# Graph attention with residual and layer norm: C12 of V ahead of the low parts of yT on VectorE, GpSimd's sums divided, the last norm by batch

**Profile.** The page is one execution under the profiler, slowest core; times in us unless marked ns, Lnnn a source line. Parts: engine busy times, 40 slices in busy tenths (PEclk is TensorE's granted clock), DMA queues, the critical chain, the costliest instruction groups (busy, mean ns, idle before and its releaser), DMA issues.

```text
span 916.2 us, 20077 instructions
## 1 busy us (share of the span) xinstructions
PE 853.6 (93%) x5824; PEld 816.2 (89%) x5824; DVE 764.7 (83%) x1850; ACT 638.1 (70%) x1690; POOL 669.9 (73%) x712
## 2 busy tenths in 40 slices
PE   7659999999999999999999999999999999999994
PEld 4659999999999999999999999999999999999983
DVE  6947888888888889888888988888898888888874
ACT  5526667767767876776777677677777767767666
POOL 6676887787788777778877777887777788777531
PEclk9789999999999999999999999999999999999997
DMA  5032434343343343344334334433433444343223
GB/s 206 29 104 81 145 127 131 124 127 120 125 143 126 122 130 120 121 131 143 126 113 139 120 112 140 143 126 104 147 121 103 149 134 135 103 147 124 79 78 114
DMA packets 54569, 112.52 MB, mean 123 GB/s; under 512 B 4240, under 2 KB 12432, under 8 KB 54416
## 3 DMA queue, kind: packets, MB, share of 16 engines
q1 hardware_dynamic: 54256, 111.69, 37.1%
q10 hardware_dynamic: 288, 0.52, 0.2%
HBM read 78.64 MB, written 33.55 MB: 122 GB/s over the span
## 4 chain that ended last, share of the span: by engine, by line
PE 71%; DVE 17%; issue 6%; ACT 2%; POOL 2%; DMA 1%; DVEq 0%; SPq 0%; ACTq 0%; POOLq 0%
PE bank L227 61%; PE bank L353 9%; DVE wy_lo L653 6%; DVE xo_lo L653 4%; DVE vt L656 3%; DVE yt L656 2%; DVE yt L698 1%; DMA wkt_raw<-in_wkt 1%; DVE masked L656 1%; ACT squares L516 1%; POOL xo_lo L919 1%; DMA raw<-in_xt 0%; ACT v_hi L480 0%; DVE masked L738 0%; DVE wkt_raw L849 0%
## 5 line engine op out<-in xcount | busy, mean ns | idle before, releaser
L227 PE MATMUL bank<-xo_hi,m_hi 128*128 128x256 f32 x896 | 253.9, 283 | 20.5 <-DVE m_lo L653 9.1
L227 PE MATMUL bank<-xo_hi,m_lo 128*128 128x256 f32 x896 | 253.6, 283 | 0.0
L227 PE MATMUL bank<-xo_lo,m_hi 128*128 128x256 f32 x896 | 253.5, 283 | 0.0
L227 PE MATMUL bank<-wy_hi,xo_hi 128*128 128x384 f32 x512 | 175.7, 343 | 26.4 <-DVE vt L656 26.1
L919 POOL TENSOR_TENSOR xo_lo<-raw,xo_hi 128x768 fp32r<-128x768 f32 (+1 forms) x124 | 187.7, 1514 | 5.1 <-ACT xo_hi L413 4.3
L227 PEld LDWEIGHTS bank<-xo_hi,m_hi 128*128 128x128 f32 x896 | 170.8, 191 | 22.4 <-issue 9.8
L919 POOL TENSOR_TENSOR wy_lo<-yt,wy_hi 128x384 fp32r<-128x384 f32 (+2 forms) x96 | 116.6, 1215 | 91.2 <-ACT wy_hi L461 66.5
L227 PE MATMUL bank<-wy_hi,xo_lo 128*128 128x384 f32 x512 | 173.5, 339 | 0.0
L227 PE MATMUL bank<-wy_lo,xo_hi 128*128 128x384 f32 x512 | 172.7, 337 | 0.0
L227 PEld LDWEIGHTS bank<-xo_hi,m_lo 128*128 128x128 f32 x896 | 170.4, 190 | 0.0
L227 PEld LDWEIGHTS bank<-xo_lo,m_hi 128*128 128x128 f32 x896 | 170.3, 190 | 0.0
(11 more groups left out here) (92 smaller groups left out, 1975.6 us busy)
## 6 DMA issues: line engine op xcount, KB each, us to landing
raw<-in_xt SPq DMA_DIRECT2D x64, 512.0 KB, 3.3
x_in<-in_x SPq DMA_DIRECT2D x64, 512.0 KB, 4.1
out_y<-x_in SPq DMA_DIRECT2D x64, 512.0 KB, 3.0
adj_in<-in_adjt SPq DMA_DIRECT2D x64, 128.0 KB, 2.1
wqt_raw<-in_wqt SPq DMA_DIRECT2D x4, 256.0 KB, 6.0
w_raw<-in_w SPq DMA_DIRECT2D x1, 1024.0 KB, 10.0
wkt_raw<-in_wkt ACTq DMA_DIRECT2D x2, 256.0 KB, 4.2
wkt_raw<-in_wkt SPq DMA_DIRECT2D x2, 256.0 KB, 7.6
```

The lines of the kernel that those rows point to most:

```text
L227: last = nc.tensor.matmul(to, lt[:, c, :], rt[:, c, :], start=opens and c == n == 0, stop=c == 1 and n == 2, skip_group_check=not opens)
```

**Old kernel.**

- time, three runs: 917.88 us median (917.45 to 918.62)
- profiled execution, its own time: 918.02 us
- its span: 916.2 us
- mean granted TensorE clock: 0.985
- TensorE busy: 853.6 us (93%)
- VectorE busy: 764.7 us (83%)
- GpSimd busy: 669.9 us (73%)
- ScalarE busy: 638.1 us (70%)
- DMA, mean: 123 GB/s
- chain that ended last: PE 71%, DVE 17%, issue 6%, ACT 2%, POOL 2%, DMA 1%

**Task.**

```python
def _layernorm(x, axis=-1, eps=1e-05):
    m = jnp.mean(x, axis=axis, keepdims=True)
    v = jnp.var(x, axis=axis, keepdims=True)
    return (x - m) / jnp.sqrt(v + eps)
...
        output = jnp.einsum('bni,io->bno', feature, weight)
        q = jnp.einsum('bni,io->bno', feature, wq)
        k = jnp.einsum('bni,io->bno', feature, wk)
        alpha = jnp.einsum('bno,bmo->bnm', q, k)
        alpha = jnp.maximum(alpha, 0.0) * (graph != 0).astype(alpha.dtype)
        alpha = jax.nn.softmax(alpha, axis=1)
        return jnp.einsum('bnm,bmo->bno', alpha, output)
    x = _layernorm(x + _L0_gnn_ref(x, adj, L0_gnn_weight, L0_gnn_wq, L0_gnn_wk), axis=-1)
```

**Change tried.** On VectorE, C12 of V is added at the end of its own half, ahead of `y_lo_d_c21`, and no longer at the start of the next; in odd halves the low part of A12 and A22 of x goes behind `y_lo_d_c21`, which is now one instruction, as is its high part on ScalarE. GpSimd's four sums are divided in two groups around the second slot of yT's low parts, and the low part of S4 of odd pairs goes to the next even half. The queue of loads follows these. In the set-up the sums and low parts of M read PSUM where they can, and low parts and sums of the first pairs are put in another order on VectorE and GpSimd. The last pair's norm and store go batch by batch, and in the last half the copy of V's rest goes behind the exponent.

```diff
@@ -87,25 +87,31 @@
         expd = sb("expd", [P, 2, nodes])
         p_hi, p_lo = sb("p_hi", [P, 2, nodes], F32R), sb("p_lo", [P, 2, nodes], F32R)
 
-        bank = [ctx.enter_context(nc.psum_tensor(f"bank{i}", [P, BANK], F32))[:, :] for i in range(8)]
+        banks = ctx.enter_context(nc.psum_tensor("banks", [P, 8, BANK], F32))
+        bank = [banks[:, i, :] for i in range(8)]
         v_a, v_b, v_c, y_a, y_b, y_c = bank[0:6]
         attended = bank[6:8]
-        m_bank = [bank[0], bank[1], bank[6], bank[7]]
+        m_at = (0, 6)
+        m_bank = [bank[m_at[i // 2] + i % 2] for i in range(chunks)]
 
         def block_of(t, h, g):
             return t[:, 2 * h - 2:2 * h, (g - 1) * HALF:g * HALF]
 
+        def m_block(h, g):
+
+            return banks[:, m_at[h - 1]:m_at[h - 1] + 2, (g - 1) * HALF:g * HALF]
+
         def v_cols(t, s):
...
@@ -165,12 +171,20 @@
                 s = k % 2
                 sp.dma_start(raw[s][:, 0:4, :], xt[r * 4 + k, :, :, :]).then_inc(raw_loaded[s], 16)
 
+            def next_raw(r, k):
+
+                sp.wait_ge(x_lo_a[k % 2], (r * 2 + k // 2) * 2)
+                sp.wait_ge(x_lo_s[k % 2], (r * 2 + k // 2) * 2)
+                load_raw(r, k)
+
             def half(r, k):
                 q = r * 4 + k
                 if there(r, k + 2):
                     if there(r, k):
                         sp.wait_ge(kept_done, q + 1)
                     sp.dma_start(adj_in[k % 2][:, :, :], adjt[q + 2, :, :, :]).then_inc(adj_loaded[k % 2], 16)
+                if k % 2 == 0 and there(r, k) and there(r, k + 5):
+                    next_raw(r, k + 5)
                 if there(r, k - 2):
                     sp.wait_ge(normalised, q - 1)
                     s = (k - 2) % 4
@@ -180,11 +194,8 @@
                     if there(r, k - 3):
                         sp.wait_ge(stored[s], (r + (k + 1) // 4) * 16)
                     sp.dma_start(x_in[s][:, :, :], x_q[q + 1, :, :, :]).then_inc(x_loaded[s], 16)
-                if there(r, k + 6):
-
-                    sp.wait_ge(x_lo_a[k % 2], (r * 2 + k // 2) * 2 + 6)
-                    sp.wait_ge(x_lo_s[k % 2], (r * 2 + k // 2) * 2 + 6)
-                    load_raw(r, k + 6)
+                if k % 2 == 0 and there(r, k + 6):
+                    next_raw(r, k + 6)
 
             for o in range(chunks):
                 sp.dma_start(wqt_raw[:, o, :], wqt[:, o, :]).then_inc(wqk_loaded[o], 16)
...
@@ -213,9 +222,11 @@
             for k in range(4):
                 half(rounds - 1, k)
             half(rounds, 0)
-            half(rounds, 1)
+            for b in range(2):
+                sp.wait_ge(normalised, pairs + b)
+                sp.dma_start(out_q[pairs - 1, :, b, :], x_in[3][:, b, :]).then_inc(stored[3], 16)
             for s in range(4):
-                sp.wait_ge(stored[s], rounds * 16)
+                sp.wait_ge(stored[s], rounds * 16 + (16 if s == 3 else 0))
 
         @block.tensor
         def _(pe):
...
@@ -451,9 +462,7 @@
             def y_hi_d_c21(r, k):
 
                 act.wait_ge(y_d_second, r * 2 + k // 2 + 1)
-                for n in (2, 3):
-                    last = nc.scalar.copy(both_slots(wy_hi[:, n, 1, :]), each_pair(yt[1][:, n, :]))
-                last.then_inc(y_hi_done, 1)
+                nc.scalar.copy(both_slots(wy_hi[:, A22:S2, 1, :]), each_pair(yt[1][:, 2:4, :])).then_inc(y_hi_done, 1)
 
             def y_hi_c12(r, k):
                 u = r * 4 + k
@@ -527,7 +536,7 @@
 
             def half(r, k):
                 j = k % 2
-                if there(r, k - 1):
+                if there(r, k - 1) and there(r, k):
                     v_rest(r, k - 1)
                 if there(r, k):
                     v_s1_copy(r, k)
@@ -539,6 +548,8 @@
                     x_hi_a11(r, k + 4)
                 if there(r, k - 1):
                     exponent(r, k - 1)
+                    if not there(r, k):
+                        v_rest(r, k - 1)
                 if there(r, k):
                     copy_alpha(r, k)
                 if there(r, k - 1):
...
@@ -645,7 +656,20 @@
             for k in range(4):
                 half(rounds - 1, k)
             half(rounds, 0)
-            half(rounds, 1)
+
+            for b in range(2):
+                one = slice(b, b + 1)
+                act.wait_ge(residual_done, pairs * 2 - 1 + b)
+                act.wait_ge(offset_done, pairs - 2)
+                nc.scalar.activation(neg_mean[1][:, one], x_sum[1][:, one], ACT.Copy, scale=-1.0 / d).then_inc(mean_done, 1)
+                act.wait_ge(mean_done, pairs + b)
+                nc.scalar.activation(squares[:, b, :], x_in[3][:, b, :], ACT.Square, bias=neg_mean[1][:, one],
+                                     accum_out=square_sum[1][:, one]).then_inc(squared, 1)
+            for b in range(2):
+                one = slice(b, b + 1)
+                act.wait_ge(offset_done, pairs + b)
+                nc.scalar.activation(x_in[3][:, b, :], x_in[3][:, b, :], ACT.Identity, bias=offset[1][:, one],
+                                     scale=rstd[1][:, one]).then_inc(normalised, 1)
 
         @block.vector
         def _(dve):
@@ -699,9 +723,8 @@
 
             def y_lo_d_c21(r, k):
                 dve.wait_ge(y_hi_done, (r * 2 + k // 2) * 4 + 3)
-                for n in (2, 3):
-                    last = low(both_slots(wy_lo[:, n, 1, :]), each_pair(yt[1][:, n, :]), both_slots(wy_hi[:, n, 1, :]))
-                last.then_inc(y_dc21_lo, 1)
+                low(both_slots(wy_lo[:, A22:S2, 1, :]), each_pair(yt[1][:, 2:4, :]), both_slots(wy_hi[:, A22:S2, 1, :])
+                    ).then_inc(y_dc21_lo, 1)
 
             def y_c12_add(r, k):
                 u, j = r * 4 + k, k % 2
...
@@ -799,10 +822,9 @@
                                         ).then_inc(var_done, 1)
 
             def half(r, k):
-                if there(r, k - 1):
-                    v_c12_add(r, k - 1)
+                if there(r, k - 1) and there(r, k):
                     row_max(r, k - 1)
-                if there(r, k + 1):
+                if there(r, k + 1) and there(r, k - 1):
                     y_c12_add(r, k + 1)
                 if there(r, k - 1):
                     v_rest_low(r, k - 1)
@@ -835,10 +857,16 @@
                     y_c21_add(r, k + 2)
                     if k % 2 == 1:
                         y_diff(r, k + 2)
-                if there(r, k + 4):
+                if k % 2 == 0 and there(r, k + 4):
                     x_lo_part(r, k + 4, A12, S1, 3, x_lo_a)
+                if there(r, k) and not there(r, k + 1):
+                    row_max(r, k)
+                if there(r, k):
+                    v_c12_add(r, k)
                 if k % 2 == 1 and there(r, k + 2):
                     y_lo_d_c21(r, k + 2)
+                if k % 2 == 1 and there(r, k + 4):
+                    x_lo_part(r, k + 4, A12, S1, 3, x_lo_a)
 
             def wqk_lo(o):
                 for n, (lo, whole, hi) in enumerate([(wq_lo, wqt_raw, wq_hi), (wk_lo, wkt_raw, wk_hi)]):
...
@@ -860,46 +888,48 @@
             wqk_lo(2)
             x_lo_part(0, 0, S1, S4, 2, x_lo_s)
             wqk_lo(3)
+            x_lo_part(0, 1, A11, A12, 1, x_lo_a)
             x_lo_part(0, 0, A12, S1, 3, x_lo_a)
             x_lo_part(0, 0, S4, S4 + 1, 4, x_lo_s)
-            x_lo_part(0, 1, A11, A12, 1, x_lo_a)
             x_lo_part(0, 1, S1, S4, 2, x_lo_s)
-            x_lo_part(0, 1, A12, S1, 3, x_lo_a)
-            x_lo_part(0, 1, S4, S4 + 1, 4, x_lo_s)
             dve.wait_ge(m_copied, 2)
-            m_sum(m_t1, block_of(m_raw, 1, 2), block_of(m_raw, 1, 1))
-            m_lo_of(A11, block_of(m_raw, 1, 1), 1)
+            m_sum(m_t1, m_block(1, 2), block_of(m_raw, 1, 1))
+            m_lo_of(A11, m_block(1, 1))
             dve.wait_ge(m_copied, 4)
             dve.wait_ge(mt_done, 1)
-            m_sum(m_t2, block_of(m_raw, 2, 2), mt[:, m_t1, :, :])
-            m_lo_of(S1, mt[:, m_t1, :, :], 2)
-            m_sum(m_t3, block_of(m_raw, 2, 2), block_of(m_raw, 1, 2))
-            m_lo_of(S2, mt[:, m_t2, :, :], 3)
-            m_sum(m_t4, block_of(m_raw, 2, 1), mt[:, m_t2, :, :])
-            m_lo_of(A12, block_of(m_raw, 2, 1), 4)
-            m_lo_of(S3, mt[:, m_t3, :, :], 5)
+            m_sum(m_t2, m_block(2, 2), mt[:, m_t1, :, :])
+            m_lo_of(S1, mt[:, m_t1, :, :])
+            m_sum(m_t3, m_block(2, 2), block_of(m_raw, 1, 2))
+            m_lo_of(S2, mt[:, m_t2, :, :])
+            dve.wait_ge(mt_done, 2)
+            m_sum(m_t4, m_block(2, 1), mt[:, m_t2, :, :])
+            x_lo_part(0, 1, A12, S1, 3, x_lo_a)
+            m_lo_of(A12, m_block(2, 1))
+            m_lo_of(S3, mt[:, m_t3, :, :])
             y_u2_add(0, 0)
-            m_lo_of(S4, block_of(m_raw, 2, 2), 6)
-            m_lo_of(A22, mt[:, m_t4, :, :], 7)
+            x_lo_part(0, 1, S4, S4 + 1, 4, x_lo_s)
+            m_lo_of(S4, m_block(2, 2))
+            m_lo_of(A22, mt[:, m_t4, :, :])
             y_u3_c22(0, 0)
+            y_c11_low(0, 0)
```

(76 more changed lines are left out.)

**After the run.** The kernel now needs 3.2% less time.

The changed kernel takes 888.5 us (median of 4, 887.8 to 889.1) against 917.7 us (916.97 to 918.62) for the kernel before: ratio 0.9681, 95% interval 0.9664 to 0.9698, so 29.2 us less. It was forecast at 893 us, 884 to 907. The span of the profiled execution fell from 916.2 to 886.6 us, by 29.6 us.

A forecast was written before the change was run, and what follows sets the result against it. The prediction took TensorE to set the steady-state pace, with a hole in every second half waiting for VectorE's sums of V. It summed 917.9 - 20 (steady state) - 4 (set-up) - 1 (end) = 893 us, range 884 to 907.

The forecast's parts named there:

- The steady state: Second halves, before S1 of V: C12 put ahead of the low parts shortens TensorE's hole, 0.5 to 0.8 us kept, 32 times.
- The sequence of low parts: VectorE, steady state: yT's low parts, now before x's and as one instruction, end about 0.4 to 1.2 us earlier.
- What comes back later: Behind yT's low parts: row maximum and C12 of y, 0.4 us each, needed by S1 of y, return some of 0.83 us.
- The way to the other side: Steady state: later row maximum and softmax make TensorE wait before attention, 0.9 us per two halves: about 920 us; slower 0.03.
- fill up: VectorE in the steady state: busy about 89% of a half against 86%, so every late step on it costs.
- The set-up: Before the steady state: GpSimd's last low parts of the first yT go ahead of a raw load; likeliest 4 us, 1 to 7.
- The end: Last norm and store: by batch, second half of the root, last scaling and store are shorter, 1 us.
- the later copy of V's rest: Last half: copying V's rest later gains as much again at most as the end's 1 us.

**Why the prediction was right.**

S1 and S3 are two of the seven block products from which TensorE forms V and y; C12 and U2 are sums of them that VectorE adds, and a low part is a subtraction on VectorE or GpSimd. A gain between two attention products is counted from the first to the next to last of the kernel.

**Main cause.** The kernel went from 917.7 to 888.5 us mainly because VectorE adds C12 of V ahead of the low parts that GpSimd blocks, and no longer behind them. Moved alone it took the kernel to 897.6 us, 20.0 of the 29.2 us; put back alone in the changed kernel it gave 909.7 us, 21.2 us more. Undoing GpSimd's new order there cost 10.5 us and undoing the single low part 2.7 us; the low part of x was not put back ahead in the changed kernel. TensorE waited 27.5 us for `vt` (the sums of V) before, 26.1 of them at S1; after, 6.9 us, none of them at S1.

**The steady state, forecast at 16 to 26 us and likeliest 20.** The mechanism was right: a hole of 0.83 us in every second half, ended by C12, and removed. The term was mis-sized: between the first and the next to last attention product 26.9 us were gained. Two things made it larger. The wait row understates the hole, since it counts from a modelled end: by the starts of the matmuls, TensorE lost 1.43 us in every two halves before, of it 1.0 to 1.2 at S1 and 0.27 at S3 with hardly a wait row, and 0.49 us after. Over the whole stretch that is 42.5 us lost before and 15.5 after. And the forecast gave the new order of GpSimd in the steady state nothing: with it (and its queue of loads) put back the changed kernel took 899.0 us, 10.5 us more, since VectorE's low parts of yT and of x took 1.71 and 1.22 us beside GpSimd's instead of 1.27 and 0.68.

**The sequence of low parts.** The forecast had the low parts of yT end 0.4 to 1.2 us earlier, by standing ahead of the low part of x and by being one instruction. Counted from the start of the difference of y ahead of them they ended after 3.18 us (418.05 behind 414.87) where it was 3.98 (431.98 behind 428.00), 0.8 us earlier, although that difference itself took 0.70 us longer. The single instruction alone took the kernel to 900.4 us; but with everything else in place, two instructions instead of one cost only 2.7 us (891.2 us). C12's move and the merge relieve the same hole (20.0 and 17.2 us alone, 29.2 us for all), so such terms do not add. The low part of x moved behind was counted as a plain gain ahead of S1; added to C12's move alone it made the kernel 4.8 us slower (902.5 against 897.6 us), because it had filled VectorE's wait for ScalarE's high part.

**What comes back later.** Some of the gain was to come back behind the low parts, at row maximum and C12 of y. Nothing did there: in the changed kernel TensorE shows no gap at S1 of y. What came back stands at S3, which the forecast did not name: there the loss grew from 0.27 to 0.49 us in two halves (9.6 to 15.2 us in all), and the 0.49 us is all that is left. U2 is added there behind the 0.94 us low part of V's rest.

**The way to the other side.** The later row maximum did not reach the attention product: TensorE waits for the softmax's low part only once, in the last half, 4.9 us (4.0 before). VectorE did not fill up as forecast either: busy 87% of a steady half (22.54 of 26.0 and 22.68 of 26.0 us), where 89% was said and 86% to 87% was measured before.

**The set-up, forecast at 4 us, 1 to 7.** To the first attention product it gained 2.2 us: inside the range, half the likeliest. The step that failed is that the first yT's last low parts come free of the raw load. The second slot's did; those of C12 of the odd pair, the next instruction of that kind in GpSimd's program, still stand behind the load and its sums. The chain of waits after:

```profile
51.61 3.40 DMA raw<-in_xt
...
57.43 0.72 POOL raw L968
58.16 0.69 POOL wy_lo L952
58.85 0.14 issue
58.98 15.38 PE banks L238 x96
```

TensorE waits 5.2 us for them, where it waited 6.8 us at this place before, for a sum of y that came behind the second slot's low parts. The clock took its share too: after the change it was granted at half speed over 44 to 50 us, where it had been at full speed before. The reading of M from PSUM, the order of the low parts of M and W, and what the clock cost were not run apart.

**The end, forecast at 1 us, and at most 1 more from the later copy of V's rest.** It gained 0.5 us from the next to last attention product on. By batch, the stretch from the first square of the last norm to the end fell from 7.6 us (908.60 to 916.2) to 6.2 us (880.41 to 886.6): 1.4 us. But the last copy of V's rest behind the exponent cost instead of saving: ScalarE starts the last high parts of the softmax 5.89 us behind the next to last attention product before and 6.78 us after, since the exponent waits for the row maximum, the copy of V's rest behind it starts 0.9 us later, and VectorE makes the low part of that copy ahead of the reciprocal that the softmax's high part waits for. ScalarE, before and then after:

```profile
901.41 0.83 ACT L480 CAST v_hi<-vt 128x768 fp32r<-128x768 f32 x1 [0.60 <-DVE vt L656]
...
903.34 0.69 ACT L505 ACTIVATE p_hi<-expd,row_inv 128x128 fp32r<-128x128 f32 x2 [0.32 <-DVE row_inv L774]
```
```profile
873.21 0.81 ACT L489 CAST v_hi<-vt 128x768 fp32r<-128x768 f32 x1
875.12 0.69 ACT L514 ACTIVATE p_hi<-expd,row_inv 128x128 fp32r<-128x128 f32 x2 [1.10 <-DVE row_inv L797]
```

That the order of the two is the cause is read from the traces; it was not run alone.

**What to carry to other kernels.**

Where one engine waits for the last of several small steps of another, put the step whose input is ready first and let it run inside a wait that is there anyway; here that alone was worth 20 of 29 us, while taking filler work out of the same wait cost 5 us. Size such a hole by the starts of TensorE's instructions, not by the wait rows, and do not add the gains of edits that relieve the same hole. Before moving a VectorE instruction that reads SBUF alone, lay GpSimd's timeline beside it.

**What the runs showed of the hardware.**

VectorE's subtractions of two SBUF operands end a nearly fixed time behind a GpSimd instruction that was running when they started: in the median 0.28 us behind it for 128x256 and 0.55 us for 128x512, in all eight kernels measured (for example 431.98 behind 431.70, 423.41 behind 423.14, 424.06 behind 423.50 us). GpSimd is held up likewise: its low part of 128x512 took 1.74 us where it started at 429.08 us, under VectorE's low part of x, and 1.30 us where it started ahead of VectorE, at 414.51 us after the change. So the 128x256 difference of y took 0.52 us in the kernel before, where a GpSimd sum ended 0.23 us after its start, and 1.22 us after the change, beside a GpSimd low part of 1.30 us. The additions that read one operand from a bank were not touched: over 400 to 480 us of the changed kernel, those of 128x256 into `vt` took 0.408 to 0.425 us. The Trainium skill, "SBUF — State Buffer", section "SBUF: two separate sides", says that the port pair which VectorE and GpSimd share is an exclusive lock held for the whole instruction, and that a VectorE operation with two SBUF inputs takes part in it; these ends, and the bank reads that are untouched, agree with it.

TensorE's clock falls in the set-up's holes: over 46 to 70 us the mean granted clock was 0.86 before and 0.77 after. In the changed kernel TensorE was busy for 0.02 us from 54 to 59 us, in the wait of 5.2 us that ends at 58.98 us; it was granted half speed (1.2 GHz) from 59 to at least 63 us and full speed (2.4 GHz) from 65 us on. It was at half speed over 44 to 50 us too, behind a stretch, 40 to 42 us, in which it was busy for 0.40 of 2 us; the kernel before was granted full speed over 36 to 50 us, where it was busy for 9.1 of 14 us. So the set-up holds more than the waits themselves; what the clock costs there was not measured apart.
